# Two graph-attention layers on 8 cores: wide projection tiles in both layers, a first projection over six tiles, and layer 1's row norm by squares of centred rows

### What does this kernel compute?

```python
for l in range(L):                                  # L = 2, x is (64, 128, 384)
    m_left = einsum('bsh,oh->bso', h, W_left[l])
    m_right = einsum('bsh,oh->bso', h, W_right[l])
    u_left = einsum('bih,bjh->bij', h, m_left) / temper
    u_right = einsum('bih,bjh->bij', h, m_right) / temper
    u = u_left * adj_tri + u_left * diag_mask + u_right * swapaxes(adj_tri, 1, 2)
    delta_exp_u = exp(u) * adj
    attention = delta_exp_u / (sum(delta_exp_u, axis=2, keepdims=True) + 1e-10)
    h_lin = einsum('bsh,oh->bso', h, W_lin[l]) + b_lin[l]
    ctx = matmul(attention, h_lin)
    h = relu(_layer_norm(ctx, ln_a[l], ln_b[l]))    # (z - mean) / (std(ddof=1) + 1e-3) * a + b
x = _layernorm(x + h)                               # (x - mean) / sqrt(var + 1e-5)
```

### What does the change do?

- In the first projection all six tiles (three left, three right) are accumulated together for the first two chunks of features; the last chunk is done tile by tile. Right weights are loaded chunk by chunk between the left ones.
- Layer 1 projects a whole group at a time like layer 0: 108 matmuls of 512 columns in place of 216 of 256 columns. The half-group steps are gone.
- Layer 1's linear weights and bias are centred (each weight row and the bias have their mean over the outputs subtracted), so that a context row has mean zero. Its norm then needs only the sum of squares, taken by ScalarE; VectorE multiplies by the gain without subtracting a mean.
- The final norm's mean comes from the residual addition's accumulator, its sum of squares from ScalarE, for all batches but the last.
- The roots of the last two batches are taken by ScalarE's Sqrt in place of GpSimd's power.
- A context multiplies by the low part of the linear projection last, not second, and waits for it only there.
- The orders of TensorE, ScalarE, VectorE and GpSimd are new. Layer 1's bias is added by one matmul in each of its eight batches, as before.

```diff
 def project_first():
+    for hc in range(HC - 1):
+        for side in (LEFT, RIGHT):
+            for part in range(3):
+                first_part_there(side, hc, part)
+                for oc in range(HC):
+                    first_part(side, oc, hc, part)
+    for side in (LEFT, RIGHT):
+        for oc in range(HC):
+            for part in range(3):
+                if oc == 0:
+                    first_part_there(side, HC - 1, part)
+                last = first_part(side, oc, HC - 1, part)
+            last.then_inc(tile_full, 1)
...
-def project_half(n, oc):
-    for side in (LEFT, RIGHT):
-        for hc in range(HC):
-            last = passes(place(key)[:, side * PAIR:(side + 1) * PAIR],
-                          w_hi[:, 1, side, hc, chunk(oc)], w_lo[:, 1, side, hc, chunk(oc)],
-                          hi[:, hc, tokens], lo[:, hc, tokens], hc == 0, hc == HC - 1)
...
 # context(k)
+    pe.wait_ge(att_hi_done, span_of(k) + 1)
+    pe.wait_ge(hlin_hi_done, k + 1)
     nc.tensor.matmul(dst, att_hi[:, b], hlin_hi[:, b, :], start=True, stop=False)
-    nc.tensor.matmul(dst, att_hi[:, b], hlin_lo[:, b, :], start=False, stop=False)
+    pe.wait_ge(att_lo_done, span_of(k) + 1)
+    nc.tensor.matmul(dst, att_lo[:, b], hlin_hi[:, b, :], start=False, stop=False)
+    drained_after(pe, ("lin", k))
+    nc.tensor.matmul(dst, att_hi[:, b], hlin_lo[:, b, :], start=False, stop=True)
...
 # TensorE's order, second half of layer 0 to the end
+    context(4) context(5) project(2, 0) project(2, 1) linear(7) project(2, 2) project(2, 3)
+    project(2, 4) context(6) context(7) project(2, 5) linear(8) scores(8) transpose(1, 0)
+    scores(9) transpose(1, 1) scores(10) transpose(1, 2) scores(11) linear(9) project(3, 0)
+    context(8) linear(10) context(9) project(3, 1) ... project(3, 5) linear(11) context(10)
+    scores(12) context(11) scores(13) linear(12) scores(14) linear(13) context(12) scores(15)
+    context(13) linear(14) linear(15) context(14) context(15)
...
 # ScalarE
+def squares(k):
+    nc.scalar.activation(z[group(k)][:, place_in_group(k)], c_bank[k % C_BANKS][:, 0:H], ACT.Square,
+                         accum_out=square_sum[:, k:k + 1]).then_inc(squares_done, 1)
+def ln_root(s):
+    nc.scalar.activation(root[:, k0:k1], square_sum[:, k0:k1], ACT.Sqrt).then_inc(act_root_done, 1)
+def out_squares(k):
+    nc.scalar.activation(z[g][:, b], residual[g][:, b], ACT.Square, bias=minus_mean[:, k:k + 1],
+                         accum_out=out_square_sum[:, k:k + 1]).then_inc(out_squares_done, 1)
+ # its order at the end
+    hlin_high(15) squares(14) out_squares(12) ln_root(7) squares(15) out_squares(13) ln_root(8)
+    output(10) output(11) out_squares(14) out_root(7) output(12) output(13) out_root(8) output(14)
...
 # VectorE
-def centre(k):
-    nc.vector.scalar_tensor_tensor(..., in0=c_bank[...], scalar=moments[:, k, 0:1], in1=gain[:],
-                                   op0=ALU.subtract, op1=ALU.mult)
+def gained(k):
+    nc.vector.tensor_tensor(z[...], c_bank[k % C_BANKS][:, 0:H], gain[:], ALU.mult)
+def linear_means():
+    nc.vector.reduce_sum(lin_sum[:], raw_w[1][LIN], axis=AXIS.X).then_inc(lin_sum_done, 1)
```

More of the change, by code:

```diff
@@ L35 @@
 DMA = 16
+PE_BIAS = 8
+ACT_ROOTS = 7
 assert NG == 2 and L == 2 and G == 4
@@ L47, in place_in_group, with step_group @@
     return k % G
+def step_group(n):
+    return n % NG
 def step_layer(n):
[L51 to L59, removed]
+    return n // NG
 SPANS = [(k, k + 2) for k in range(0, BATCHES - 2, 2)] + [(BATCHES - 2, BATCHES - 1), (BATCHES - 1, BATCHES)]
-OUT_SPANS = [s for s, (k0, k1) in enumerate(SPANS) if k0 >= LAYER1]
+FIRST_OUT_SPAN = LAYER1 // 2
 def span_of(k):
-    return [s for s, (k0, k1) in enumerate(SPANS) if k0 <= k < k1][0]
+    return k // 2 if k < BATCHES - 1 else len(SPANS) - 1
 def u_bank_of(k):
@@ L78, in scores_before @@
     return max(same) + 1 if same else 0
[L81 to L92, removed]
+TILES = [
[5 rows of a table added]
+    ("m", 3, 3), ("m", 3, 4), ("m", 3, 5), ("lin", 11), ("lin", 12), ("lin", 13), ("lin", 14), ("lin", 15),
+]
 TILE_NUMBER = {key: i for i, key in enumerate(TILES)}
@@ L112, in tiles_before, with m_number @@
     return sum(TILE_BANK[k] == TILE_BANK[key] for k in TILES[:TILE_NUMBER[key]])
-M_TILES = [key for key in TILES if key[0] in ("m", "half")]
-M_NUMBER = {key: i for i, key in enumerate(M_TILES)}
+def m_number(n, t):
+    return n * SIDES * HC + t
 def build(nc, x_tok, x_feat, adj_pair, w_feat, b_lin, ln_feat, gain_in, offset_in, identity_in,
@@ L322, in bank_free @@
                     pe.wait_ge(tile_drained[TILE_BANK[key]], tiles_before(key))
-            def project_first():
-                for hc in range(HC):
[L327 to L348, removed]
-                for hc in range(HC):
-                    if n == 0 and t == HC:
-                        pe.wait_ge(w0_lo_done, HC + hc + 1)
+            def first_part_there(side, hc, part):
+                if part == 0:
+                    pe.wait_ge(x0_hi_done, hc + 1)
+                    pe.wait_ge(w0_hi_done, SIDES * hc + side + 1)
+                elif part == 1:
+                    pe.wait_ge(x0_lo_done, hc + 1)
+                else:
+                    pe.wait_ge(w0_lo_done, SIDES * hc + side + 1)
@@ new lines, in first_part @@
+            def first_part(side, oc, hc, part):
+                w = w_lo if part == 2 else w_hi
+                x = ht_lo[0] if part == 1 else ht_hi[0]
+                return nc.tensor.matmul(place(("m", 0, side * HC + oc))[:], w[:, 0, side, hc, chunk(oc)], x[:, hc, :],
+                                        start=hc == 0 and part == 0, stop=hc == HC - 1 and part == 2)
+            def project_first():
+                for hc in range(HC - 1):
[11 more added lines that the diff above has]
+                        last.then_inc(tile_full, 1)
@@ L352, in project @@
+            def project(n, t):
+                key, layer, side, oc = ("m", n, t), step_layer(n), t // HC, t % HC
+                hi, lo = ht_hi[step_group(n)], ht_lo[step_group(n)]
+                bank_free(key)
+                if layer == 1 and t % HC == 0:
+                    pe.wait_ge(w1_lo_done, side + 1)
+                for hc in range(HC):
                     if n == 1 and t == 0:
                         pe.wait_ge(x1_lo_done, hc + 1)
-                    last = passes(place(key)[:], w_hi[:, 0, side, hc, chunk(oc)],
-                                  w_lo[:, 0, side, hc, chunk(oc)],
+                    if layer == 1 and t == 0:
+                        drained_after(pe, ("ht", step_group(n), hc))
+                    last = passes(place(key)[:], w_hi[:, layer, side, hc, chunk(oc)],
+                                  w_lo[:, layer, side, hc, chunk(oc)],
@@ L378, in linear @@
                 if k == 0:
-                    pe.wait_ge(w0_lo_done, 2 * HC + 1)
+                    pe.wait_ge(lin0_lo_done, 1)
+                if k == G:
+                    pe.wait_ge(x1_lo_done, HC)
                 if k == LAYER1:
+                    pe.wait_ge(lin1_lo_done, HC)
+                if layer == 1 and place_in_group(k) == 0:
+                    drained_after(pe, ("ht", group(k), HC - 1))
+                if k == PE_BIAS:
                     pe.wait_ge(bias_lo_done, 1)
-                    pe.wait_ge(constants_set, 6)
-                if layer == 1:
+                    pe.wait_ge(constants_set, 7)
+                if k >= PE_BIAS:
                     nc.tensor.matmul(place(key)[:, 0:H], pick_rows[:], bias_rows[:], start=True, stop=False)
@@ L387, in linear, with scores @@
                                   w_hi[:, layer, LIN, hc, :], w_lo[:, layer, LIN, hc, :],
-                                  layer == 0 and hc == 0, hc == HC - 1)
+                                  k < PE_BIAS and hc == 0, hc == HC - 1)
                 last.then_inc(tile_full, 1)
-            def scores(k, n=None):
+            def scores(k):
+                n, first_of_group = k // G, place_in_group(k) == 0
                 hi, lo, tokens = ht_hi[group(k)], ht_lo[group(k)], chunk(place_in_group(k))
@@ L395, in scores @@
                 for hc in range(HC):
-                    if n is not None:
-                        drained_after(pe, ("m", n, HC + hc) if n < NG else ("half", n, hc))
+                    if first_of_group:
+                        drained_after(pe, ("m", n, HC + hc))
                     last = passes(score_place(k), hi[:, hc, tokens], lo[:, hc, tokens],
@@ L404, in context @@
             def context(k):
[L405 to L410, removed]
+                dst, b = c_bank[k % C_BANKS][:, 0:H + ONES], place_in_group(k)
+                if k == 0:
+                    pe.wait_ge(constants_set, 7)
+                if C_BANKS <= k < LAYER1 + C_BANKS:
+                    pe.wait_ge(normalised, k - C_BANKS + 1)
+                elif k >= LAYER1 + C_BANKS:
+                    pe.wait_ge(gained_done, k - LAYER1 - C_BANKS + 1)
```

(245 more changed lines are left out.)

429 lines of the change are left out of this document (222 added, 207 removed), and 5 rows, old and new, of the table TILES.

### What did one profiled run look like?

One profiled execution on the slowest core, in us unless ns is written; L12 is line 12 of the kernel. 1 busy time (PEld: TensorE's weight loads), 2 busy tenths in 40 slices (PEclk: granted clock), 3 DMA queues, 4 the chain that ended last, 5 costly groups with the idle time before them and its releaser, 6 DMA issues.

```text
span 126.3 us, 1891 instructions; the slowest of 8 cores (124.5 to 126.3 us)
## 1 busy us (share of the span) xinstructions
PE 111.0 (88%) x707; PEld 105.0 (83%) x707; DVE 91.2 (72%) x233; ACT 55.5 (44%) x100; POOL 10.7 (8%) x25
## 2 busy tenths in 40 slices
PE   6499999999999999999999799999999999993000
PEld 6377889999888899999999799999999999991000
DVE  0279049879598656697578375998688788998981
ACT  4134373356414665972345659420413141451270
POOL 2000000000002200000021000200010203001430
PEclk9967999999999999999999999999999999999555
DMA  4899999991000000003900000000000000011044
GB/s 89 154 297 301 162 336 327 311 250 41 0 0 3 0 5 0 0 3 126 377 0 0 0 0 0 5 0 0 0 0 5 0 3 0 0 58 66 0 194 180
DMA packets 4184, 10.40 MB, mean 82 GB/s; under 512 B 592, under 2 KB 2128, under 8 KB 4176
## 3 DMA queue, kind: packets, MB, share of 16 engines
q1 hardware_dynamic: 4176, 10.29, 27.5%
HBM read 8.72 MB, written 1.57 MB: 81 GB/s over the span
## 4 chain that ended last, share of the span: by engine, by line
PE 83%; DVE 5%; DMA 4%; issue 3%; ACT 2%; POOL 1%; POOLq 0%; SPq 0%
PE tile L318 16%; PE tile L317 16%; PE tile L316 16%; PE tile L338 6%; PE u_bank L318 4%; PE u_bank L317 4%; PE u_bank L316 4%; DMA x_in<-x_feat_dram 4%; PE c_bank L421 2%; PE tile L436 2%; PE c_bank L425 2%; PE c_bank L422 2%; PE c_bank L317 2%; PE c_bank L316 2%; PE c_bank L318 2%
## 5 line engine op out<-in xcount | busy, mean ns | idle before, releaser
L316 PE MATMUL tile<-ht_hi,w_hi 128*128 128x256 f32 (+1 forms) x90 | 27.4, 305 | 0.0
L317 PE MATMUL tile<-ht_lo,w_hi 128*128 128x256 f32 (+1 forms) x90 | 27.4, 304 | 0.0
L318 PE MATMUL tile<-ht_hi,w_lo 128*128 128x256 f32 (+1 forms) x90 | 27.4, 304 | 0.0
L318 PEld LDWEIGHTS tile<-ht_hi,w_lo 128*128 128x128 f32 x90 | 17.2, 191 | 0.7
L317 PEld LDWEIGHTS tile<-ht_lo,w_hi 128*128 128x128 f32 x90 | 17.2, 191 | 0.6
L316 PEld LDWEIGHTS tile<-ht_hi,w_hi 128*128 128x128 f32 x90 | 17.1, 190 | 0.6
L316 PE MATMUL tile<-w_hi,ht_hi 128*128 128x384 f32 x48 | 16.3, 339 | 0.0
L318 PE MATMUL tile<-w_hi,ht_lo 128*128 128x384 f32 x48 | 16.1, 335 | 0.0
L317 PE MATMUL tile<-w_lo,ht_hi 128*128 128x384 f32 x48 | 16.1, 335 | 0.0
L1085 POOL TENSOR_TENSOR root<-moments,half 128x2 f32<-128x2 f32 (+1 forms) x9 | 6.4, 706 | 100.1 <-DVE moments L824 100.1
L316 PE MATMUL u_bank<-m_hi,ht_hi 128*128 128x256 f32 x48 | 13.7, 285 | 0.0
(11 more groups left out here) (86 smaller groups left out, 219.4 us busy)
## 6 DMA issues: line engine op xcount, KB each, us to landing
residual<-x_tok_dram SPq DMA_DIRECT2D x2, 768.0 KB, 6.2
z<-w_feat_dram SPq DMA_DIRECT2D x6, 192.0 KB, 6.4
residual<-w_feat_dram SPq DMA_DIRECT2D x2, 576.0 KB, 15.6
out_dram<-residual SPq DMA_DIRECT2D x3, 384.0 KB, 2.4
adj<-adj_pair_dram SPq DMA_DIRECT2D x2, 512.0 KB, 12.9
x_in<-x_feat_dram SPq DMA_DIRECT2D x3, 256.0 KB, 5.8
x_in<-x_feat_dram SPq DMA_DIRECT2D x1, 768.0 KB, 13.5
hlin<-w_feat_dram SPq DMA_DIRECT2D x1, 576.0 KB, 8.7
```

What stands on the lines that cost most here:

```text
L316: nc.tensor.matmul(dst, lhs_hi, rhs_hi, start=first, stop=False)
L317: nc.tensor.matmul(dst, lhs_hi, rhs_lo, start=False, stop=False)
L318: return nc.tensor.matmul(dst, lhs_lo, rhs_hi, start=False, stop=last)
```

### How long did it take before?

| | before |
|---|---|
| time, median of 2 runs | 127.66 us (127.64 to 127.68) |
| the profiled execution's own time | 128.13 us |
| its span, slowest core (core 2) | 126.3 us |
| spans of all cores | 124.5 to 126.3 us |
| busy: TensorE, VectorE, ScalarE, GpSimd | 111.0, 91.2, 55.5, 10.7 us |
| TensorE matmuls recorded | 707 |
| TensorE's share of the chain that ended last | 83% |
| mean granted clock, core 2 (the other cores) | 0.949 (0.962 to 0.974) |

### What did the forecast say?

TensorE's back-to-back matmuls were taken to bound the kernel. Width 1.1 us, the two waits 0.7 and 0.8 us and the tail 1.2 us, with the start unchanged, gave 3.8 us off: 123.9 us, between 122.2 and 126.3.

### Faster or slower?

The kernel now needs 2.4% less time.

The changed kernel takes 0.976 of the time of the kernel before (95% interval 0.9738 to 0.9781): of 127.66 us that leaves about 124.6 us, 3.1 us less. In some executions two or four cores of the changed kernel run at a lower clock for most of the program, which lifts the median of all its runs to 125.01 us and core 4 of this profile to 133.7 us, and all comparisons here leave such executions and cores out.

The account below looks back on a forecast made before the run.

Parts of the forecast that it names:

- Width: Projections: 216 matmuls of 256 columns cost 25.9 us, 108 of 512 columns 24.8 us, so 1.1 us less.
- The transpose's wait: Transpose waiting 0.67 us for normalised rows: a projection tile, linear tile and score now precede it, removing the wait; 0.7 us.
- The last context: Gap of 1.56 us before the last context: shrinks, since only its third matmul needs the low part; 0.8 us.
- The end: Tail after the last matmul: VectorE loses two statistics rounds and a GpSimd round trip, ScalarE squares ahead of outputs; 1.2 us.
- The start: First projection: unchanged, the same 54 matmuls begun when the same first chunk of x lands, at the same low clock.
- The other side: Whole-group steps: drains become waits of about 1 us in three places, tail gains nothing; about 128.0 us, no separate chance.

### Why was the prediction right, and where its terms were wrong?

The forecast was 123.9 us, faster by more than 2%, with a range of 122.2 to 126.3; the kernel takes about 124.6 us. Sum and sign were right, and two of the reasons given for it were not. On core 2, the row (from the first linear matmul to the start of the last matmul) and the end (from there to the end of the span) lost 3.4 us together (95.54 to 92.86 and 10.24 to 9.51), where 3.8 were forecast. The start scatters by 1 us and more from core to core, so the terms below are read from row and end.

- **Main cause.** The largest part of the gain comes from the statistics of layer 1's rows and of the output rows, which went from VectorE to ScalarE, and from the new order of the engines that uses what VectorE gained. With the statistics put back on VectorE (and the last roots on GpSimd) the kernel took 131.2 us, 1.03 times the kernel before; with only those roots on GpSimd it took 123.7 us. From the first linear matmul to the last matmul, and from there to the end, the two differ by 5.8 us (95.7 and 12.2 us against 92.7 and 9.4), more than the 3.1 us of the whole change: the new order without it is a loss. What the statistics alone would bring in the old order was not run, so the split between them and the order stays open. Before the last matmul VectorE was busy 98% of 12.8 us in the one, 94% of 12.2 us in the other. Between the kernel before and the changed one this can account for contexts with 1.1 us less waiting and an end shorter by 0.7 us, 1.8 of the 3.4 us. The rest is layer 1's wider projections and a transpose that no longer waits, both below.
- **Width, forecast 1.1 us because two 256-column matmuls start 0.24 us apart and one of 512 columns 0.23.** Right between the two traces: layer 1's projections took 25.9 us before and 24.9 after (all projections of the row 0.92 us less). But with two 256-column matmuls in place of each 512-column one in the changed kernel they took only 0.55 us more, so half of the 1.05 us is shown to be the width, and the rest stays open.
- **The transpose's wait, forecast 0.7 us because more work of TensorE stands between the context and the transpose.** Right in cause and size: the wait is gone, and the scores with it took 0.63 us less. The rows that the transpose needs were ready 3.78 us behind the start of the context's last matmul before and 4.29 us after, so that the chain got longer; the transpose itself moved from 3.84 to 5.06 us behind that matmul. Moving the context back towards the transpose did not test this, since TensorE then waited 2.35 us elsewhere, for the low part of the bias.
- **The last context, forecast 0.8 us because only its third matmul needs the low part.** This step failed. The gap did shrink, from 1.56 to 0.46 us, but with the low part put back early the time was 124.4 us, and all from the first linear matmul to the end of the span took as long as in the changed kernel: the last matmul came 0.4 us later and the end was 0.5 us shorter. By then the time is set by ScalarE's and VectorE's queues, not by TensorE, so a gap of TensorE there has no price of its own.
- **The end, forecast 1.2 us for two rounds of row statistics and a trip to GpSimd less.** Mis-sized: 0.7 us. From the last matmul to the last output it did lose 1.26 us (7.35 to 6.09). But the last two stores, issued 0.74 us apart before, are now issued 0.37 us apart, the last one 0.28 us after its data are ready, and from the last output's start to the end of the span it takes 3.4 us in place of 2.9. The end's gain came with VectorE's shorter queue (with the statistics back on VectorE the end took 12.2 us); GpSimd's round trips, which the forecast counted as well, were no part of it: with the last roots back on GpSimd the end was the same 9.4 us, and the row 0.2 us shorter, without the table load of 1.28 us on ScalarE. That this term and the one before it come to 1.8 us where 2.0 were forecast is in part luck: the gap was priced for the wrong reason and the end too high.
- **The start, forecast as unchanged.** Good enough for the time, and not quite true of the mean core: three tiles first took 14.1 to 14.2 us from the first projection matmul to the first linear one on the mean core, six tiles 13.1 to 13.9. With the old start put back the ratio was 0.971 (0.966 to 0.976), no loss that can be told.
- **The other side, whole-group steps whose drains become waits of 1 us in three places.** None came in layer 1: TensorE waits in only three places on most cores (the warm-up, the first chunk of x, the last context), and none is a score tile that waits for a drained projection. Such waits come only in layer 0, in the first scores, and only on two cores whose start was quick (their scores took 0.4 and 1.2 us more).

The table load bears on a page: the Trainium skill, in "ScalarE: Activation LUTs", section "What ACT_TABLE_LOAD costs", puts a switch of tables at 1.28 us of load and about 1.38 us of draining. The trace agrees on the load (1.28 us at 110.08) and shows no drain: the high part ahead of it ended at 110.06 us and the Sqrt behind it started at 111.38, so here the switch cost the load alone.

### What carries over to other kernels?

Before giving a wait on the busiest engine a price, look whose queue the chain follows there: near the end of this kernel TensorE still computes, but the queues of ScalarE and VectorE set the time, and closing 0.4 us of TensorE's gap bought nothing. Count the work of a second engine by stage, not by its share of the span: at 72% on the whole VectorE looked idle enough, while from 15 us ahead of the last matmul on, 5.8 us hung on its statistics. When starts scatter by 2 us from core to core, read an experiment from the stretches that repeat to 0.1 us.

### What did the runs show of the hardware?

A single wait can lower the clock behind it. In the changed kernel with batch 7's context moved behind the next projection tile, TensorE waited 2.35 us on every core. On core 1 the granted clock was then 0.50, the 1.2 GHz level, for the next 3 us and 0.93 in the 3 us after; on core 6 the same wait left it at 1.00. In the same stretch it was 0.50 to 0.69 on five other cores, and 1.00 on core 7. The stretches of core 1, then of core 6 (the third number from the right is the clock):

```profile
74.00:77.00 3.00, 3.00 (x10) 3.00 (x11) 0.49 (x3) 1.24 (x2) 0.28 (x1) 0.50 0.00 0
77.00:80.00 3.00, 3.00 (x25) 3.00 (x25) 0.56 (x1) 1.43 (x3) 0.00 (x0) 0.93 0.00 0
```

```profile
74.00:77.00 3.00, 3.00 (x26) 3.00 (x26) 0.56 (x1) 2.00 (x5) 0.00 (x0) 1.00 0.00 0
```

Six of the eight cores paid for it: from the first linear matmul to the last matmul they took 96.95 to 97.07 us against 95.56 and 95.57 on the other two, so that a wait of 2.35 us cost up to 1.5 us more.
